# Left projection in float32r parts, in place of raw fp32 and float16 parts, in an eight-core graph-attention kernel

**Trace summary.** How to read it: one execution, slowest core, us unless ns; L and a number is a source line. 1 busy time by engine, 2 the same in 40 slices (tenths; PEclk the granted TensorE clock), 3 DMA queues, 4 the chain that set the end, 5 groups by cost and what they waited for, 6 DMA issues and landing times.

```text
span 184.1 us, 2781 instructions; the slowest of 8 cores (181.0 to 184.1 us)
## 1 busy us (share of the span) xinstructions
PE 175.1 (95%) x1030; PEld 94.2 (51%) x1030; DVE 133.8 (73%) x256; ACT 72.6 (39%) x132; POOL 87.8 (48%) x108
## 2 busy tenths in 40 slices
PE   7798999999999999999999999999997999999990
PEld 3343444444444699445565655545563654544460
DVE  0378896996952339984487999999929998975133
ACT  0202936824912221133225155251325436356381
POOL 2002992904000000253186866576617967897841
PEclk9999999999999999999999999999999999999997
DMA  5994996960000000203000422206972202011043
GB/s 112 249 311 132 247 317 221 400 295 0 2 4 0 0 4 0 87 34 114 0 0 0 53 50 43 43 4 117 308 104 57 46 14 71 14 57 57 3 166 119
DMA packets 13788, 17.74 MB, mean 96 GB/s; under 512 B 8384, under 2 KB 8656, under 8 KB 13648
## 3 DMA queue, kind: packets, MB, share of 16 engines
q1 hardware_dynamic: 11728, 13.25, 24.7%
q10 hardware_dynamic: 2048, 4.33, 8.5%
HBM read 13.63 MB, written 2.11 MB: 85 GB/s over the span
## 4 chain that ended last, share of the span: by engine, by line
PE 56%; DMA 14%; POOL 10%; DVE 8%; ACT 6%; issue 4%; ACTq 1%; POOLq 0%; DVEq 0%
PE banks L433 27%; PE banks L467 20%; DMA wg<-k_row 7%; DMA xT<-xT 6%; PE banks L585 6%; POOL xT L1274 3%; PE banks L561 2%; ACT xs L802 2%; POOL lnp L1294 2%; POOL low_g_late L1274 2%; ACTq L676 1%; ACT squares_of L796 1%; POOL wg L1281 1%; POOL wl L1281 1%; DVE a_row L1084 1%
## 5 line engine op out<-in xcount | busy, mean ns | idle before, releaser
L467 PE MATMUL banks<-zg 128*128 128x128 f16 (+3 forms) x216 | 25.0, 272 | 0.0
L467 PE MATMUL banks<-zl 128*128 128x128 f16 (+3 forms) x216 | 24.9, 272 | 0.0
L433 PE MATMUL banks<-wvo,xs 128*128 128x512 f16 x96 | 22.0, 379 | 0.0
L536 PE MATMUL banks<-vo,wl 128*128 128x512 f16 x96 | 21.7, 379 | 0.1
L536 PE MATMUL banks<-vo,wg 128*128 128x512 f16 (+2 forms) x120 | 21.6, 336 | 0.0
L433 PE MATMUL banks<-xs,wg 128*128 128x512 f16 x96 | 21.0, 379 | 0.0
L467 PEld LDWEIGHTS banks<-zl 128*128 128x128 f16 x216 | 16.3, 98 | 8.3
L467 PEld LDWEIGHTS banks<-zg 128*128 128x128 f16 x216 | 16.4, 100 | 7.2
L1303 POOL TENSOR_TENSOR norm<-sq,half 128x8 f32<-128x8 f32 x1 | 1.7, 1663 | 31.9 <-DVE sq L1005 31.9
L536 PEld LDWEIGHTS banks<-vo,wg 128*128 128x128 f16 x120 | 10.8, 98 | 9.4
L561 PE MATMUL banks<-xT,low_l 128*128 128x512 f32 x32 | 14.3, 597 | 0.9 <-DMA xT<-xT 0.9
(11 more groups left out here) (155 smaller groups left out, 297.3 us busy)
## 6 DMA issues: line engine op xcount, KB each, us to landing
mask<-adj SPq DMA_DIRECT2D x1, 4096.0 KB, 23.9
xs<-x ACTq DMA_DIRECT2D x1, 2048.0 KB, 14.0
y<-xs SPq DMA_DIRECT2D x7, 256.0 KB, 2.0
low_l<-WlT SPq DMA_DIRECT2D x4, 256.0 KB, 7.9
xT<-xT ACTq DMA_DIRECT2D x4, 256.0 KB, 8.4
xT<-xT ACTq DMA_DIRECT2D x2, 512.0 KB, 11.1
low_l<-Wg_blocks SPq DMA_DIRECT2D x2, 512.0 KB, 6.1
low_l<-Wv SPq DMA_DIRECT2D x2, 512.0 KB, 9.1
```

Of the source, the lines that this page charges most:

```text
L433: last = nc.tensor.matmul(out, left(a, c), right(b, c), start=(n == 0), stop=(n == len(passes) - 1))
L467: last = nc.tensor.matmul(gram[k][:, place], z[k][:, l, c, tokens], z[k][:, r, c, others], start=(c == 0 and n == 0), stop=(c == DC - 1 an ...
L536: last = nc.tensor.matmul(out, left[:, a, j, :], vo[:, b, j, cols], start=(n == 0), stop=(n == len(passes) - 1))
```

**Starting point.**

| | us |
|---|---|
| median time (2 runs, 185.41 to 186.23) | 185.82 |
| the profiled execution: its time | 185.83 |
| its span, slowest core (all cores: 181.0 to 184.1) | 184.1 |
| TensorE busy in the span | 175.1 (95%) |
| VectorE busy | 133.8 (73%) |
| GpSimd busy | 87.8 (48%) |
| ScalarE busy | 72.6 (39%) |
| the raw fp32 matmuls of the left projection, busy | 14.3 |
| the mask's load, issue to landing | 23.9 |

**Reference program.**

```python
# x: (8, 1024, 512) fp32, adj: (1024, 1024) 0/1, the weights 512x512 fp32
z_l = einsum('bnd,ed->bne', h, W_lang)          # the left projection
z_g = einsum('bnd,ed->bne', h, W_grav)
v   = einsum('bnd,ed->bne', h, W_V)
zn  = z_l / max(norm(z_l), EPS)
A_l = max(zn @ zn.T, 0) * not_eye
d2  = max(sq + sq.T - 2 * z_g @ z_g.T, 0)       # sq: row sums of z_g**2
A_g = exp(-d2 / (2 * sigma**2)) * not_eye
K_l, K_g = A_l * mask / rowsum, A_g * mask / rowsum
K   = w_l * K_l + (1 - w_l) * K_g               # w_l = sigmoid(gate_logit)
y   = layernorm(x + (K @ v) @ W_O.T)            # mask is adj
```

**Modification.**

- **Left projection.** Both halves of z_l are now made from unscaled float32r parts. ScalarE copies a piece of W_lang or x into a float32r tile (the high part); the low part is the fp32 piece minus the high part, written as float32r, by GpSimd for the weights and the second half of x and by VectorE for the first half of x. Three passes as before, so 48 matmuls with 512 moving columns for each half, in place of 16 raw fp32 matmuls for the first half and 48 float16 matmuls for the second. The second half now runs feature block by feature block.
- **Scales.** The scales of x and of the left weights are found in one step ("xl"), and TensorE's transposes for it now stand in the second half.
- **Warm-up.** The last of three warm-up matmuls has 512 columns, not 128.
- **Mask.** The float32r tiles share memory with the mask and with z_g's parts; the mask's load waits until both halves of z_l are done.
- x still gets its scaled float16 parts for z_g and the products with x; the float16 parts of W_lang are gone.

```diff
-WARM_UP = (512, 512, 128)
+WARM_UP = (512, 512, 512)
...
+        with ExitStack() as early:
+            wr = early.enter_context(nc.sbuf_tensor("wr", [P, 2, DC, D], F32R))
+            xr = [early.enter_context(nc.sbuf_tensor(f"xr{h}", [P, 2, DC, BANK], F32R)) for h in range(HALVES)]
         mask = sb("mask", [P, NT * NT, P])
+        zg = sb("zg", [P, 2, DC, N], F16)
...
+            sp.wait_ge(proj_ready, 2 * RAW)
             sp.dma_start(mask[:], adj).then_inc(mask_loaded, DMA)
...
+            left_pairs = ((HI, HI), (LO, HI), (HI, LO))
+
             def left_first_half():
                 for d in range(DC):
...
+                    for n, (a, b) in enumerate(left_pairs):
+                        if b == HI:
+                            pe.wait_ge((wr_hi, wr_lo)[a], d + 1)
+                        if a == HI:
+                            pe.wait_ge((xr_hi, xr_lo)[b][0], d + 1)
+                        for c in range(DC):
+                            last = nc.tensor.matmul(setup_bank(c), wr[:, a, d, c * P:(c + 1) * P], xr[0][:, b, d, :],
+                                                    start=(d == 0 and n == 0), stop=(d == DC - 1 and n == 2))
+                            if d == DC - 1 and n == 2:
+                                last.then_inc(proj_ready, 1)
 
             def left_second_half():
...
+                for c in range(DC):
+                    if RAW + c >= SETUP_BANKS:
                         bank_free(RAW + c - SETUP_BANKS)
...
+                    for n, (a, b) in enumerate(left_pairs):
+                        for d in range(DC):
+                            if c == 0 and n == 0 and d == 0:
+                                pe.wait_ge(wr_hi, DC)
+                            if c == 0 and a == HI:
+                                pe.wait_ge((xr_hi, xr_lo)[b][1], d + 1)
+                            if c == 0 and a == LO and d == 0:
+                                pe.wait_ge(wr_lo, DC)
+                            last = nc.tensor.matmul(setup_bank(RAW + c), wr[:, a, d, c * P:(c + 1) * P],
+                                                    xr[1][:, b, d, :], start=(n == 0 and d == 0),
+                                                    stop=(n == 2 and d == DC - 1))
+                            if (c, n, d) == (0, 0, 1):
+                                spread_top("xl")
+                            if (c, n, d) == (1, 2, 1):
+                                spread_top("g")
+                    last.then_inc(proj_ready, 1)
...
-            act.wait_ge(scale_ready, scales["l"])
-            for piece in pieces_of[WL]:
-                split_w(piece)
-            act.wait_ge(scale_ready, scales["x"])
+            for d in range(DC):
+                act.wait_ge(wl_loaded[d], DMA)
+                nc.scalar.copy(wr[:, HI, d, :], w32[WL][:, d, :]).then_inc(wr_hi, 1)
+                act.wait_ge(x_loaded[d], DMA)
+                nc.scalar.copy(xr[0][:, HI, d, :], xT32[:, 0, d, :]).then_inc(xr_hi[0], 1)
+            for d in range(DC):
+                act.wait_ge(x_loaded[DC + d // 2], DMA)
+                nc.scalar.copy(xr[1][:, HI, d, :], xT32[:, 1, d, :]).then_inc(xr_hi[1], 1)
+            act.wait_ge(scale_ready, scales["xl"])
...
+            def split_xr(d):
+
+                dve.wait_ge(xr_hi[0], d + 1)
+                nc.vector.tensor_tensor(xr[0][:, LO, d, :], xT32[:, 0, d, :], xr[0][:, HI, d, :],
+                                        ALU.subtract).then_inc(xr_lo[0], 1)
+
...
+            wl_top(0)
+            x_top_piece(0)
+            split_xr(0)
+            wl_top(1)
+            x_top_piece(1)
+            split_xr(1)
+            wl_top(2)
+            split_xr(2)
+            x_top_piece(2)
+            split_xr(3)
+            wl_top(3)
             for n in range(DC - 1, DC + 2):
                 last = x_top_piece(n)
...
+            w_scale("xl", X, WL + 1)
+            link(w_top(WG))
+            highest(wmax[:, WG:WG + 1], wpart[:, WG % 3, 0:2])
+            z_lo(0, setup_jobs[0][1])
+            split_x(0)
             w_scale("g", WG, WG + 1)
+            for c in range(1, DC):
+                split_x(c)
+            z_lo(1, setup_jobs[1][1])
+            split_w(pieces_of[WG][0])
+            z_lo(2, setup_jobs[2][1])
+            z_lo(3, setup_jobs[3][1])
+            split_w(pieces_of[WG][1])
...
+            for d in range(DC):
+                pool.wait_ge(wr_hi, d + 1)
+                nc.gpsimd.tensor_tensor(wr[:, LO, d, :], w32[WL][:, d, :], wr[:, HI, d, :],
+                                        ALU.subtract).then_inc(wr_lo, 1)
+            for d in range(DC):
+                pool.wait_ge(xr_hi[1], d + 1)
+                nc.gpsimd.tensor_tensor(xr[1][:, LO, d, :], xT32[:, 1, d, :], xr[1][:, HI, d, :],
+                                        ALU.subtract).then_inc(xr_lo[1], 1)
```

More of the change, by code:

```diff
@@ L29 @@
 U32 = mybir.dt.uint32
+F32R = mybir.dt.float32r
 I32 = mybir.dt.int32
@@ L43 @@
 DMA = 16
-WARM_UP = (512, 512, 128)
+WARM_UP = (512, 512, 512)
 HI, LO = 0, 1
 L, G = 0, 1
-WL, WG, WV, WO, WVO = range(5)
+X, WL, WG, WV, WO, WVO = range(6)
 def program(nc, x, xT, adj, WlT, Wg_blocks, Wv, WoT, gate_logit, log_sigma, y):
@@ L72, in program @@
     x_pieces = [(0, c, c + 1) for c in range(DC)] + [(1, c, c + 2) for c in range(0, DC, 2)]
-    w_pieces = [(WL, c, c + 1) for c in range(DC)]
-    w_pieces += [(n, c, c + 2) for n in (WG, WV, WO) for c in range(0, DC, 2)]
+    w_pieces = [(n, c, c + 2) for n in (WG, WV, WO) for c in range(0, DC, 2)]
     w_pieces.append((WVO, 0, DC))
-    pieces_of = [[p for p, piece in enumerate(w_pieces) if piece[0] == n] for n in range(5)]
+    pieces_of = [[p for p, piece in enumerate(w_pieces) if piece[0] == n] for n in range(WVO + 1)]
     setup_jobs = [("raw", (L, c, 0)) for c in range(DC)] + [("z", (L, c, 1)) for c in range(DC)]
@@ L99, in program @@
     hi_after = {3: pieces_of[WG], 11: pieces_of[WV], 12: pieces_of[WO]}
-    tops = {name: n + 1 for n, name in enumerate(("l", "x", "g", "vo", "wvo"))}
+    tops = {name: n + 1 for n, name in enumerate(("xl", "g", "vo", "wvo"))}
     scales = tops
@@ L145, in program @@
         xs = sb("xs", [P, 2, DC, N], F16)
-        z = [sb("zl", [P, 2, DC, N], F16), sb("zg", [P, 2, DC, N], F16)]
+        z = [sb("zl", [P, 2, DC, N], F16), zg]
         vo = sb("vo", [P, 2, NT, D], F16)
@@ L159, in program @@
         wpart = sb("wpart", [P, 3, DC])
[L160 to L163, removed]
+        wmax = sb("wmax", [P, WVO + 1])
+        wtop = sb("wtop", [P, WVO + 1])
+        wscale = sb("wscale", [P, WVO + 1])
+        wtmp = sb("wtmp", [P, WVO + 2])
         xpart = sb("xpart", [P, len(x_pieces)])
[L165 to L168, removed]
+        sx = wscale[:, X:X + 1]
         fraw = sb("fraw", [P, 1])
@@ L210, in program @@
         out_ready = signal("out_ready")
+        wr_hi = signal("wr_hi")
+        wr_lo = signal("wr_lo")
+        xr_hi = [signal(f"xr_half{h}_hi") for h in range(HALVES)]
+        xr_lo = [signal(f"xr_half{h}_lo") for h in range(HALVES)]
         x_hi = [signal(f"x_half{h}_hi") for h in range(HALVES)]
@@ L254, in program @@
         halves_ready = signal("halves_ready")
-        wl_scaled = signal("wl_scaled")
-        wl_lo = signal("wl_lo")
         x_scaled = signal("x_scaled")
@@ L320, in program @@
         low_l_flat = flat(low_l, "p s q -> p (s q)")
-        w32 = [low_l_flat[:, n * DC * D:(n + 1) * DC * D].rearrange("p (c e) -> p c e", c=DC) for n in (WL, WG, WV)]
+        w32 = [None]
+        w32 += [low_l_flat[:, n * DC * D:(n + 1) * DC * D].rearrange("p (c e) -> p c e", c=DC) for n in range(3)]
         w32 += [flat(vo, "p h t d -> p (h t d)").bitcast(F32)[:, 0:DC * D].rearrange("p (c e) -> p c e", c=DC),
@@ L329, in program @@
         wo_s = in_parts(flat(vo, "p h t d -> p (h t d)")[:, 2 * DC * D:4 * DC * D])
-        w_split = [wl, wg, wv_s, wo_s, wvo]
+        w_split = [None, None, wg, wv_s, wo_s, wvo]
         kt = [flat(w, "p h c e -> p (h c e)").rearrange("p (s h t q) -> p s h t q", s=2, h=2, t=NT)[:, s]
@@ L425, in three_passes @@
                     if w_part is not None and (a, b) == (LO, HI) and c == 0:
-                        pe.wait_ge(w_lo, w_part - DC + 1)
+                        pe.wait_ge(w_lo, w_part + 1)
                     if right_part is not None and n in (0, DC):
-                        pe.wait_ge((w_hi, w_lo)[n // DC], right_part + 1 - (n // DC) * DC)
+                        pe.wait_ge((w_hi, w_lo)[n // DC], right_part + 1)
                     if between is not None:
@@ L570, in left_second_half @@
-            def left_second_half():
[L571 to L583, removed]
-                        bank_free(RAW + c - SETUP_BANKS)
[L585 to L590, removed]
+                    for n, (a, b) in enumerate(left_pairs):
[8 more added lines that the diff above has]
+                                last.then_inc(proj_ready, 1)
@@ L595, in z_job @@
                 w_part = pieces_of[WG][c // 2] if n < G_FROM + DC else None
```

(50 more changed lines are left out.)

**Predicted.** It took TensorE to bound the kernel where the change acts: z_l's second half ending near 28.9 us instead of 31.58 gains 2.7 us, 185.8 - 2.7 = 183.1 us. It predicted 183.2 us, 8 times in 10 between 181.5 and 186.3.

**Effect.** Run time went down by 1.4%.

The changed kernel took 182.7 us (median of 11 runs) against 185.5 us before; the ratio is 0.9856, with a 95% interval of 0.9817 to 0.9895: about 2.7 us less. One of the 11 runs after (208.7 us), two of the 10 before (209.84 and 210.57) and some in the experiments, among them four of the five with only the second half in float32r (211.1 to 211.6), had several cores in a slower state at a lower clock, and the ratios and comparisons leave them out. The profiled execution, on its slowest core, has a span of 181.5 us (before 184.1).

The account below looks back on a forecast made before the run.

Parts of the forecast that it names:

- a little for what might be lost: Behind z_l: VectorE, almost full, may hold back a bank or a scale; sum 183.1 us, forecast 183.2 us.
- let the second half start at once: Between z_l's halves: first half ends near 18.0 us, then TensorE waits only about 0.3 us for VectorE's maxima.
- as the prediction had it for the mask: Mask load, from the second half's end on: still early enough, with no term in the sum.
- one float32r matmul: Both halves of z_l: one pass each at float16's 0.216 us step, 10.4 us per half; first half 3.6 us less.
- two would step at 0.43: Rival, z_l's halves: two passes, 20.7 us each, about 203 us; strongest way to slower (over 2% slower: 0.11).
- The start: Ahead of z_l's first half: a chunk first passes ScalarE, two copies of 0.70 us, so TensorE starts near 7.1 us.
- The 0.5 us wait for the second piece of data: Early in z_l's first half: TensorE waits some 0.5 us for the second chunk.
- VectorE's maxima: Before z_l's second half: the maxima, which ended at 16.2 us before, come near 18.3 us.
- The four subtractions: VectorE during z_l's first half: four more subtractions, about 0.7 us each, put the maxima later.
- 0.3 us had been allowed: Between z_l's halves: TensorE waits about 0.3 us for VectorE's maxima.
- z_g was put at 28.9 us: End of z_l's second half, with the transposes: near 28.9 us instead of 31.58, a gain of 2.7 us.
- the shift reached the end whole: Behind the setup TensorE runs back to back, so a shift of z_g's start should reach the end nearly whole.

**Why the prediction was right on the time, and where its steps were off.**

The prediction said 183.2 us, from 185.8 less a gain of 2.7 us and a little for what might be lost; measured were 182.7 against 185.5.

**The main cause is shown: TensorE's work ahead of z_g got shorter, 14.0 us of raw fp32 matmuls becoming about 11.1 us of float32r ones, with the clock kept up and no wait for a scale behind them.** In the profiled executions z_g's first matmul moved from a median over the cores of 30.99 us to 29.02. In the same medians the first half, from its first matmul to the second half's, went from 14.9 us (with two transposes and, on five cores, a wait for a scale) to 11.1; the second half, which now holds those transposes, went from 10.5 to 11.3; and the first matmul began 1.1 us later, at 6.6. With the first half put back to raw fp32 and the rest of the change kept, z_g stood at 31.7 us and a single run took 185.86 us. On the fp32 price, the Trainium skill, page "FP8 and Floating Point Precision", section "TensorE Precision Notes", gives true FP32 four passes through the array; the trace agrees: 16 raw matmuls in 14.0 us are 0.875 us each, 4.05 times the 0.216 us of a float16 one with the same 512 columns.

**The second half in float32r is what lets the shorter first half count.** With the first half alone changed (and the short warm-up kept) the kernel took 189.7 us, 4.2 us more than before. On six cores the short warm-up also slowed the first half; but on the two that it spared z_g still began at 33.5 us, 2.5 us behind the median before: TensorE waited 1.7 us for the maxima of x and 1.8 us for its first scaled part, and then took 7.03 us for 24 matmuls instead of 5.18, with a granted clock of 0.50. The prediction let the second half start at once, which held; it didn't say that this was the condition of the gain.

**The warm-up was missing from the sum.** The prediction gave it no term. With its last matmul put back to 128 columns the changed kernel took 184.06 us, so half of the gain hangs on it. The parts must be copied first, so TensorE's first real matmul comes later, and behind the short warm-up it sat idle for 0.9 to 2.3 us. On five of eight cores the first half then took 12.75 to 13.7 us by its records instead of 11.1 to 11.6. On three of the five the granted clock fell to 0.50 after the work had resumed; on the other two it is first recorded, at 1.00, only at 10.3 and 13.3 us, and until then matmuls stepped at 0.427 us, the step that goes with 0.50 on the three. Put into the kernel before by itself, the long warm-up changed nothing (0.9985, interval 0.9957 to 1.0014), nor did loading the mask later (0.9983, 0.9958 to 1.0009), as the prediction had it for the mask.

**The step that was mis-sized: one float32r matmul.** The prediction took float16's step of 0.216 us, so 10.4 us for each half. One pass was right (two would step at 0.43), but the step was 0.2285 us in the second half (26 in 5.94 us) and 0.229 in the first (48 in 11.00 us on core 0, to the start of the next job), so the halves' matmuls took 11.0 and 10.9 us: 1.2 us more than at the float16 step. It is not the weight load that sets this: cut into pieces of 256 columns, matmuls stepped at 0.119 us, below the load's record of 188 ns. What the extra 13 ns of a step are stays open.

**Smaller steps.** The start was put at 7.1 us; the cores began at 6.3 to 7.6. The 0.5 us wait for the second piece of data shows by half: on the slowest core the first 12 matmuls took 2.98 us, 0.24 us more than at the step of 0.2285. VectorE's maxima were put at 18.3 us; the last one was written at 18.4 on that core, but not for the reason given. The four subtractions were put at 0.7 us each and took 1.18 to 1.35; before the change VectorE had stood idle for inputs (1.69 us ahead of its third reduction, 0.45 after), and the subtractions filled such time, which the sum left out: the agreement is luck. TensorE didn't wait for the maxima (0.3 us had been allowed), since the first half ended no sooner. In the slowest core's chain z_g was put at 28.9 us and came at 29.73.

**Why the sum came out in spite of that: in part by luck.** From the slowest core before to the slowest after, z_g's start in the chain moved from 31.58 to 29.73 us, 1.85 us and not 2.7. The rest of that pair's gain is one transfer of the transposed rows late in the kernel, 13.59 us before and 12.76 after, which the change doesn't touch and for which the prediction had no term. Over all runs compared, the median core's span fell by 2.0 us, from 182.0 to 180.0, as z_g's median start did, so the shift reached the end whole, as predicted. The slowest core, which is the metric, gained 2.5 us on average (183.7 to 181.2): it now lies 1.15 us above the median core instead of 1.7. Why it is nearer to the others was not isolated, and the half microsecond that it adds to the gain was in no step of the prediction.

**What to carry to other kernels.**

When a raw fp32 product is there only because a scale isn't known yet, unscaled float32r parts can do it in three passes at nearly float16's step; but see that the work behind it needs no scale either, or the time saved turns into a wait. Where copies ahead of the first matmul delay it, stretch the warm-up to reach it, and read the granted clock on every core, not only on the slowest, and hold it against the matmuls' steps: ahead of its first record the column says 1.00 whatever the steps are. Take the gain from the median core's chain as well as the slowest's: the difference between them has its own scatter.

**What the runs showed of the hardware.**

With the first half alone in float32r, a wait of 1.7 us, one transpose and a wait of 1.8 us came ahead of the second half, and on all eight cores the granted clock fell to 0.50, on six of them 0.1 to 1.1 us after the work had resumed and on two before; 24 matmuls took 7.0 to 7.9 us instead of 5.18. In the kernels that begin with float32r parts, idle gaps of 1.6 us and more behind the warm-up always came with a slower first half. Gaps of 0.9 to 1.3 us did so on three cores only, and on these three the clock is first recorded, at 1.00, at 10.3 to 10.8 us, on the others at 4.1 to 6.1. And the clock could fall when TensorE was already at work again: in the changed kernel with the short warm-up, core 5 resumed at 7.04 us, and by 8.0 us its clock was 0.50. The Trainium skill, page "TensorE: Matmul & The Clock Gate", section "What's actually happening", says that the default state is throttled and that activity releases it; the trace agrees, by the steps: the fp32 warm-up's records come 0.85 us apart, against 0.43 to 0.44 us for the same size once the clock is up.

A float32r weight load shows 188 ns, a float16 one 98 ns, and yet float32r matmuls cut into pieces of 256 columns stepped at 119 ns, and those of 128 columns at 110.
